# Delta-rule attention: the leaf inverses travel as diagonal blocks in one orientation, and two projections join the key product

## The chip, the cores and the metric

One core of a Trainium2 chip runs the whole program in one launch. The engines are TensorE (PE: matmuls and, as matmuls with an identity, transpositions), VectorE (DVE), ScalarE (ACT), GpSimd (POOL) and SyncE (SP), which here only issues transfers (DMAs). Each engine works through its own list in order and waits on semaphores that other engines or transfers raise. The metric is the time of one launch on the device in microseconds (us).

## The reference

Input x is 32 sequences of 256 tokens of 128 values. Four layers follow each other, each behind a layer norm and added to x: gated delta-rule attention, a feed-forward layer, a state-space layer, the feed-forward layer again. The change lies in the attention alone:

```
q, k, v = x @ Wq + bq, x @ Wk + bk, x @ Wv + bv
k = k / max(norm(k), 1e-12)
alpha, beta, gate = sigmoid(x @ Wa + ba), sigmoid(x @ Wb + bb), sigmoid(x @ Wg + bg)
for each token t:
    S = S @ (alpha_t * (I - beta_t * k_t k_t^T)) + beta_t * v_t k_t^T
    o_t = (q_t @ S) * gate_t
y = o @ Wo + bo
```

alpha and beta are one number for each token; Wa and Wb are 128x1.

## The kernel before

The recurrence is not stepped through. For each block of 128 tokens ("tile") the products of the keys, weighted by alpha and beta, make a triangular 128x128 matrix LT with ones on its diagonal, and the kernel needs its inverse in two orientations, T and its transpose R. A group is four tiles (two sequences); there are 16 groups.

**The inverse** is built in levels. The eight 16x16 blocks on the diagonal of each tile ("leaves") are inverted first, by POOL, which holds one leaf in each of 32 partitions (leafV, four tiles by eight leaves, 256 numbers each). Then PE doubles the block size three times: Z4, T4 (16 to 32), Z5, T5 (32 to 64), Z6, R6 (64 to 128), with DVE or ACT between them. Z4 needs T with the leaf inverses on the diagonal and zeros elsewhere; T4 needs the same of R.

**The journey of the leaves.** A leaf lies across 16 partitions of LT, and must come into one partition, and back. SP does it through DRAM: LT is stored whole to LT_dram; the leaves are gathered from there into leafV; POOL inverts; DVE writes the two orientations leafT and leafR (`leaf_done`); SP scatters them into T_dram and R_dram, which were filled with zeros at the start; and loads the whole of both into Tm and Rm (`T_in`, `R_in`). PE waits for `T_in` ahead of Z4 and for `R_in` ahead of T4.

**The pipeline.** A "half" h works on four groups at once: group h begins (b: projections, keys, decays, LT), group h-1 has its leaves inverted (s), group h-2 is inverted upwards (i), group h-3 ends (e: state, output, residual), and the next group is normalised (nxt). There are 19 halves; halves 3 to 15 have all parts. Every engine's list is written by hand in this order by a function called once a half (`attention_half`, for SP `leaves_half`), so that an engine which waits holds back all that stands behind in its list, of whatever group. In DVE's list the leaf result of group h-1 is written close to the end of half h, ahead of the residual of group h-3 alone.

**Names.** ab_mm, k_mm, v_mm: projections; abc: broadcasts of alpha and beta along a tile by PE transpositions into begin_bank[1]; corr and WT: products of the ending group; LTraw: LT before POOL sets its diagonal to one (`LT_done`). `mv` are the statistics of the layer norm on DVE, from which POOL makes rstd and DVE shift. In the trace "arena" holds most working tiles, "ff" holds Tm, Rm, WT and others, "bank" is PSUM.

Of the kernel before, what the change touches and what calls it, by code (L numbers as in the profile page):

```python
# [12 lines left out]
P = 128  # L13
# [3 lines left out]
STREAMS = 2  # L17
# [6 lines left out]
ROW_PAD = P + 1  # L24
SETS = 4
LEVELS = (4, 5)
LAG_INV, LAG_END = 2, 3
FF_BLOCKS = HIDDEN // P
# [28 lines left out]
def build(nc, x_in, Wq, bq, Wk, bk, Wv, bv, Wa, ba, Wb, bb, Wg, bg, Wo, bo,  # L57
# [7 lines left out]
    with ctx:  # L65
        def sb(name, shape, dt=f32):
            return ctx.enter_context(nc.sbuf_tensor(name, shape, dt))

        def sem(name):
            return ctx.enter_context(nc.semaphore(name))  # L70
# [8 lines left out]
        def pace(name):  # L79
            paced.append(sem(name))  # L80
            return paced[-1]
# [13 lines left out]
        wk_sb, wv_sb = sb("wk_sb", [P, P]), sb("wv_sb", [P, P])  # L95
        wab_sb = sb("wab_sb", [P, 2])
# [40 lines left out]
        def carver():  # L137
# [24 lines left out]
        leafV, leafR, leafT = ([sb(f"leaf{n}{u}", [leaf_rows, LEAF * LEAF]) for u in U] for n in "VRT")  # L162
        leaf_tmp = sb("leaf_tmp", [leaf_rows, LEAF * LEAF // 4])

        LT_dram = [nc.dram_tensor(f"LT_dram{u}", [GROUP_TILES, ROW_PAD, P], f32).ap() for u in U]
        T_dram = [nc.dram_tensor(f"T_dram{u}", [GROUP_TILES, ROW_PAD, P], f32).ap() for u in U]
        R_dram = [nc.dram_tensor(f"R_dram{u}", [GROUP_TILES, ROW_PAD, P], f32).ap() for u in U]

# [22 lines left out]

        first_x_in, second_x_in, rest_x_in, x_out = (sem(n) for n in ("first_x_in", "second_x_in", "rest_x_in", "x_out"))
# [8 lines left out]
        k_mm, v_mm, ab_mm, q_mm, g_mm, kT_mm, abc_mm, G_mm, w0_mm, corr_mm, WT_mm, PT_mm, OT_mm, y_mm = (  # L201
            pace(n) for n in ("k_mm", "v_mm", "ab_mm", "q_mm", "g_mm", "kT_mm", "abc_mm", "G_mm",
# [12 lines left out]
        diag_zeroed, LT_out, leaf_in, T_out, R_out, T_in, R_in = (  # L215
            sem(n) for n in ("diag_zeroed", "LT_out", "leaf_in", "T_out", "R_out", "T_in", "R_in"))
# [19 lines left out]
        def tile4(ap):  # L236
            return ap.rearrange("p (t c) -> p t c", t=GROUP_TILES)
# [20 lines left out]
        TILE_LEAF = LEAF * P + LEAF  # L258
# [17 lines left out]
        def dram_leaves(ap):  # L276

            flat = ap.rearrange("t r c -> (t r c)").rearrange("(g x) -> g x", x=TILE_LEAF)
            return flat[:, 0:LEAF * P].rearrange("g (s c) -> g s c", c=P)[:, :, 0:LEAF]

        def dram_tiles(ap):
            return ap[:, 0:P, :].rearrange("t p c -> p t c")
# [60 lines left out]
        def _(sp):  # L343
# [50 lines left out]
            sp.wait_ge(tables_in, 16)  # L394
            zeros = eye_zero[:, P:2 * P].unsqueeze(1).broadcast_to([P, GROUP_TILES, P])
            for scratch in (*T_dram, *R_dram):
                sp.dma_start(dram_tiles(scratch), zeros).then_inc(diag_zeroed, 16)
            sp.wait_ge(diag_zeroed, 16 * 2 * STREAMS)

            def leaves_half(b, s, i, e, nxt):  # L400

                if b is not None:
                    n, k = b
                    sp.wait_ge(LT_done, done(n))
                    sp.dma_start(dram_tiles(LT_dram[k % 2]), tile4(LT[k][:, 0:GROUP])).then_inc(LT_out, 16)
                if s is not None:
                    n, k = s
                    sp.wait_ge(leaf_done, done(n))
                    sp.dma_start(dram_leaves(T_dram[k % 2]), leaf_grid(leafT[k % 2][:, :])).then_inc(T_out, 16)
                    sp.dma_start(dram_leaves(R_dram[k % 2]), leaf_grid(leafR[k % 2][:, :])).then_inc(R_out, 16)  # L410
                if b is not None:
                    n, k = b
                    sp.wait_ge(LT_out, landed(n))
                    sp.wait_ge(leaf_done, done(n - 2))
                    sp.dma_start(leaf_grid(leafV[k % 2][:, :]), dram_leaves(LT_dram[k % 2])).then_inc(leaf_in, 16)
                if s is not None:
                    n, k = s
                    sp.wait_ge(R6_mm, done(n - 2))
                    sp.wait_ge(T_out, landed(n))
                    sp.dma_start(tile4(Tm[k % 2]), dram_tiles(T_dram[k % 2])).then_inc(T_in, 16)  # L420
                    sp.wait_ge(WT_mm, done(n - 2))
                    sp.wait_ge(R_out, landed(n))
                    sp.dma_start(tile4(Rm[k % 2]), dram_tiles(R_dram[k % 2])).then_inc(R_in, 16)
# [13 lines left out]
        def _(pool):  # L437
            nc.gpsimd.memset(half_neg[:, :], -0.5).then_inc(consts_set, 1)
            nc.gpsimd.memset(eps_cols[:, :], LN_EPS).then_inc(consts_set, 1)
            nc.gpsimd.memset(ones_col[:, :], 1.0).then_inc(consts_set, 1)  # L440
            nc.gpsimd.memset(dstep[:, :], 0.0).then_inc(consts_set, 1)
            pool.wait_ge(consts_set, 4)
# [311 lines left out]
        def _(dve):  # L754
# [44 lines left out]
            dve.wait_ge(consts_set, 4)  # L799
# [24 lines left out]
            def attention_half(b, s, i, e, nxt):  # L824

                if nxt is not None:
                    stats_at(*nxt)
                if b is not None:
                    n, k = b
                    dve.wait_ge(ab_mm, done(n))  # L830
                    nc.vector.tensor_tensor(tile4(ablog[k % 2]), tile4(begin_bank[1][:, 0:2 * GROUP_TILES]),
                                            per_tile(bab_row[:, :]), ALU.add).then_inc(ablog_done, 1)
                    dve.wait_ge(k_mm, done(n))
                    nc.vector.tensor_tensor(tile4(kb[k % 2]), tile4(begin_bank[0][:, :]), per_tile(bk_row[:, :]),
                                            ALU.add).then_inc(kb_done, 1)
# [43 lines left out]
                if i is not None:  # L879
                    n, k = i  # L880
                    dve.wait_ge(T4_done, done(n))
                    nc.vector.transpose(Rm[k % 2], Tm[k % 2]).then_inc(R4_done, 1)
                    masked(5, k, Z5_mm, n, W5_done)
# [284 lines left out]
        def _(pe):  # L1168
# [28 lines left out]
            def times_T(n, k, level, T_mm):  # L1197

                for t in range(GROUP_TILES):
                    last = mm(inv_bank[0][:, half_cols(t)], Rm[k % 2][:, cols(t)], Wlev[level][k % 2][:, half_cols(t)],  # L1200
                              start=True, stop=True)
                last.then_inc(T_mm, 1)

            def attention_half(b, s, i, e, nxt):

                if b is not None:
                    n, k = b
                    pe.wait_ge(xnT_done, done(n))
                    pe.wait_ge(LTraw_done, done(n - 1))
                    for t in range(GROUP_TILES):  # L1210
                        last = mm(begin_bank[1][:, 2 * t:2 * t + 2], xnT[k][:, cols(t)], wab_sb[:, :], start=True, stop=True)
                    last.then_inc(ab_mm, 1)
                    for t in range(GROUP_TILES):
                        last = mm(begin_bank[0][:, cols(t)], xnT[k][:, cols(t)], wk_sb[:, :], start=True, stop=True)
                    last.then_inc(k_mm, 1)
# [88 lines left out]
                if i is not None:  # L1304
# [3 lines left out]
                    times_T(n, k, 5, T5_mm)  # L1308
# [102 lines left out]
            pe.wait_ge(consts_set, 4)  # L1411
# [166 lines left out]
```

## Time and profile before

| What | Value |
|---|---|
| median of 3 runs | 1010.67 us (1010.19 to 1013.47) |
| the profiled execution, own time | 1009.58 us |
| its span, first to last instruction | 1007.8 us |
| mean granted clock of PE | 0.934 |
| PE busy | 867.0 us (86%) |
| DVE busy | 760.7 us (75%) |
| ACT busy | 465.6 us (46%) |
| POOL busy | 415.2 us (41%) |
| transfers | 26.35 MB, 75026 packets, 29536 of them under 512 B |

Attention takes the first third of the span, until about 354 us. The shares are means over the whole program, whose other layers have other limits; what a change in attention is worth is read from the attention's own stretch, in the order in time. A "granted clock" of 1.00 is 2.4 GHz, 0.50 is 1.2 GHz; a mean between them is a stretch with some of each.

### The profile page before, as it was taken

Reading aid. Unit: us, or ns where it says so; the run is one execution under the profiler, and the core shown is the slowest. Engines: PE = TensorE matmul, PEld = TensorE weight load, DVE = VectorE, ACT = ScalarE, POOL = GpSimd, SP = SyncE. Lnnn points to the kernel's source line nnn. Section 1 sums busy time; section 2 is a strip of 40 time slices with the busy share of each in tenths; the row PEclk is TensorE's granted clock in tenths of the full one; section 3 lists DMA queues with packets and bytes.
Section 4 is the critical chain, followed back from the end, with each engine's and each line's share of the span. In section 5 each row is a group of like instructions: output and inputs, shape, how many; then the busy total and the mean of one; then the engine's idle time right before and its main releaser. Section 6 shows DMA issues by size and latency. Waiting matters only on the chain.

```text
span 1007.8 us, 18069 instructions
## 1 busy us (share of the span) xinstructions
PE 867.0 (86%) x5410; PEld 665.4 (66%) x5410; DVE 760.7 (75%) x2030; ACT 465.6 (46%) x911; POOL 415.2 (41%) x748
## 2 busy tenths in 40 slices
PE   2589999999998789997878797878889797879998
PEld 1478888888886657774646465555556464656776
DVE  1467877777785377767898998989888989947885
ACT  2234343443433467765434344534444353426775
POOL 0456666666664022111434443534435344442121
PEclk9579999999999999997979798999979899988999
DMA  8322121211212000000000000000000000000112
GB/s 227 78 51 57 47 61 37 70 38 47 61 36 49 12 1 0 0 2 0 1 1 1 0 0 0 0 0 0 0 0 0 0 0 0 0 1 22 42 42 63
DMA packets 75026, 26.35 MB, mean 26 GB/s; under 512 B 29536, under 2 KB 74720, under 8 KB 74976
## 3 DMA queue, kind: packets, MB, share of 16 engines
q1 hardware_dynamic: 74976, 25.72, 10.0%
q8 instruction: 27, 0.44, 0.2%
q14 instruction: 23, 0.19, 0.1%
HBM read 15.23 MB, written 10.49 MB: 26 GB/s over the span
## 4 chain that ended last, share of the span: by engine, by line
PE 52%; issue 21%; DVE 8%; POOL 7%; ACT 4%; DMA 3%; POOLq 0%; ACTq 0%; DVEq 0%; SPq 0%
PE bank L1379 9%; PE bank L1359 4%; PE bank L1358 4%; PE bank L1424 3%; POOL arena L525 3%; PE bank L1200 3%; PE bank L1470 2%; PE bank L1539 2%; DMA ff<-T_dram 2%; PE bank L1524 2%; PE bank L1288 2%; PE bank L1193 2%; PE bank L1275 2%; PE bank L1256 2%; PE bank L1175 1%
## 5 line engine op out<-in xcount | busy, mean ns | idle before, releaser
L525 POOL TENSOR_TENSOR arena<-arena 128x768 f32<-128x768 f32 x64 | 115.4, 1807 | 155.6 <-DVE arena L1044 77.9
L1044 DVE TENSOR_TENSOR_SCAN arena<-bank,tab 128x256 f32<-128x256 f32 (+1 forms) x256 | 121.1, 534 | 33.6 <-PE bank L1458 32.5
L1034 DVE SCALAR_TENSOR_TENSOR arena<-bank,convw_sb,arena 128x510 f32<-128x510 f32 (+2 forms) x192 | 135.3, 732 | 1.5 <-ACT arena L688 1.5
L448 POOL TENSOR_TENSOR var_eps<-mv,eps_cols 128x4 f32<-128x4 f32 x66 | 13.1, 199 | 254.1 <-DVE mv L765 189.8
L1470 PE MATMUL bank<-arena 128*64 128x256 f32 x256 | 88.8, 432 | 29.2 <-POOL arena L525 29.2
L1379 PEld LDWEIGHTS bank<-downT,ff 128*128 128x128 f32 x768 | 89.5, 192 | 8.8 <-DVE ff L961 6.4
L1379 PE MATMUL bank<-downT,ff 128*128 128x128 f32 x768 | 91.3, 275 | 2.4 <-DVE ff L961 2.4
L659 ACT ACTIVATE ff<-bank 128x512 f32<-128x512 f32 x96 | 56.8, 591 | 58.2 <-PE bank L1359 58.2
L694 ACT ACTIVATE arena<-arena 128x512 f32<-128x512 f32 x64 | 39.8, 622 | 92.2 <-DVE arena L1034 92.1
L562 ACT ACTIVATE xn<-x_all,shift,rstd 128x128 f32 (+1 forms) x192 | 78.5, 481 | 0.1
L1424 PE MATMUL bank<-xnT,win_sb 128*128 128x512 f32 x128 | 72.2, 670 | 1.6 <-DVE arena L1034 1.6
L688 ACT ACTIVATE arena<-bank,convb_sb,convw_sb 128x512 f32<-128x512 f32 x64 | 49.7, 777 | 48.1 <-PE bank L1424 46.8
L472 POOL TENSOR_TENSOR leafV<-leafV,leaf_tmp 32x14 f32<-32x14 f32 (+6 forms) x224 | 62.2, 278 | 17.6
L451 POOL TENSOR_TENSOR rstd<-var_eps,half_neg 128x4 f32<-128x4 f32 x66 | 66.6, 1009 | 6.4 <-POOL var_eps L448 2.4
L468 POOL TENSOR_TENSOR leaf_tmp<-leafV 32x14 f32<-32x14 f32 (+6 forms) x224 | 56.2, 251 | 24.5 <-DMA leafV<-LT_dram 10.3
L961 DVE SCALAR_TENSOR_TENSOR ff<-bank,ff 128x512 f32<-128x512 f32 x96 | 64.3, 686 | 2.1 <-ACT ff L659 0.7
L819 DVE SCALAR_TENSOR_TENSOR arena<-bank,arena 128x256 f32<-128x256 f32 (+1 forms) x128 | 44.6, 410 | 26.6 <-PE bank L1275 18.4
L579 ACT ACTIVATE ff<-bank 128x256 f32<-128x256 f32 (+2 forms) x80 | 33.9, 424 | 64.6 <-PE bank L1200 35.6
L1470 PEld LDWEIGHTS bank<-arena 128*64 128x64 f32 x256 | 30.8, 148 | 40.8 <-POOL arena L525 35.5
L1472 PEld LDWEIGHTS bank<-arena 128*64 128x64 f32 x256 | 38.9, 152 | 25.0 <-issue 7.9
L1472 PE MATMUL bank<-arena 128*64 128x128 f32 x256 | 54.2, 297 | 0.0
L529 POOL TENSOR_TENSOR arena<-arena 128x512 f32<-128x512 f32 x32 | 40.6, 1270 | 31.8 <-DVE arena L1055 30.7
(166 smaller groups left out, 2023.3 us busy)
## 6 DMA issues: line engine op xcount, KB each, us to landing
LT_dram<-arena SPq DMA_DIRECT2D x16, 256.0 KB, 2.3
ff<-T_dram SPq DMA_DIRECT2D x16, 256.0 KB, 3.0
ff<-R_dram SPq DMA_DIRECT2D x16, 256.0 KB, 3.3
out<-x_all SPq DMA_DIRECT2D x8, 512.0 KB, 3.2
x_all<-in_L_attn_a_x SPq DMA_DIRECT2D x7, 512.0 KB, 7.3
x_all<-in_L_attn_a_x SPq DMA_DIRECT2D x2, 256.0 KB, 3.3
T_dram<-tab SPq DMA_DIRECT2D x2, 256.0 KB, 2.7
R_dram<-tab SPq DMA_DIRECT2D x2, 256.0 KB, 3.3
```

The costliest lines, as they stand in the source:

```text
L451: nc.gpsimd.tensor_tensor(rstd[u][:, :], var_eps[u][:, :], half_neg[:, :], ALU.pow).then_inc(rstd_done, 1)
L472: nc.gpsimd.tensor_tensor(V[:, 0:s, s + 1:LEAF], V[:, 0:s, s + 1:LEAF], prod, ALU.subtract).then_inc(leaf_step, 1)
L525: nc.gpsimd.tensor_tensor(score[h % 2][u], cb[u], hgam[h % 2][u], ALU.mult).then_inc(score_done[u], 1)
L562: last = nc.scalar.activation(xn[u][:, cols(t)], x_all[:, ds(pair * PAIR_COLS + u * GROUP + t * P, P)], ACT.Identity, scale=rstd[u][:, t:t ...
L659: nc.scalar.activation(silu_g[u][:, j, :], bank[u][(1, 3, 1)[j]][:, :], ACT.Silu, scale=DEQUANT).then_inc(silu_done[u], 1)
L961: nc.vector.scalar_tensor_tensor(hidT[u][:, j, :], bank[u][(2, 0, 2)[j]][:, :], DEQUANT, silu_g[u][:, j, :], ALU.mult, ALU.mult).then_inc( ...
L1034: nc.vector.scalar_tensor_tensor(acc, src, convw_sb[:, q, TAPS - 1 - s:TAPS - s], acc, ALU.mult, ALU.add).then_inc(tap_done[v], 1)
L1044: last = nc.vector.tensor_tensor_scan(hgam[h % 2][u][:, strip(b, c)], bank[u][(3, 0)[h % 2]][:, b * SEQ + c * P:(b + 1) * SEQ], eye_zero[: ...
L1379: last = mm(to, hidT[u][:, j, cols(t)], downT[:, j, :], start=(j == 0), stop=(j == FF_BLOCKS - 1))
L1424: mm(bank[v][(0, 3, 1, 0)[r]][:, :], win_sb[:, INNER + r * P:INNER + (r + 1) * P], xnT[v][:, :], start=True, stop=True).then_inc(conv_mm[v ...
L1470: mm(yh[:, b * SEQ:(b + 1) * SEQ], xh[:, 2 * b, :], score[h % 2][u][:, strip(b, 0)], start=True, stop=False)
L1472: last = mm(yh[:, b * SEQ + P:(b + 1) * SEQ], xh[:, 2 * b + 1, :], score[h % 2][u][:, strip(b, 1)], start=False, stop=True)
```

## The change

1. Of LT only the leaves are stored: eight transfers a group, one for each leaf position, of 16 partitions x 4 tiles x 16 numbers, into V_dram, which has leafV's own layout, so that one plain load fills leafV.
2. DVE writes one orientation, leafR. One plain store puts it in R_dram, and eight transfers bring the leaves to the diagonal of R_leaf, a new tile that POOL fills with zeros once at the start. T_dram and the zeroing of DRAM are gone.
3. The other orientation Tm is made by DVE from R_leaf, by a transposition in 32x32 blocks, as the first instruction of the half; it waits for `R_in`. Z4 waits for it (`T_done`). T4 takes R_leaf directly.
4. Wa and Wb stand behind Wk in one tile of 130 columns. One product for each tile gives k, a and b; the matmuls ab_mm are gone. Three tiles lie in begin_bank[0], the fourth in begin_bank[1], so the two bias additions become four, and abc, which overwrites begin_bank[1], waits for `kb_done` as well.

The core of the diff; the first `attention_half` in it is that of DVE, the second that of PE.

```diff
+KAB = P + 2
-        wk_sb, wv_sb = sb("wk_sb", [P, P]), sb("wv_sb", [P, P])
-        wab_sb = sb("wab_sb", [P, 2])
+        wkab_sb, wv_sb = sb("wkab_sb", [P, KAB]), sb("wv_sb", [P, P])
+        wk_sb, wab_sb = wkab_sb[:, 0:P], wkab_sb[:, P:KAB]
...
+        def leaves_at(ap, g):
+            return ap.rearrange("(t g) (r c) -> g r t c", g=LEAVES, c=LEAF)[g]
+        def on_diag(ap, g):
+            return tile4(ap[g * LEAF:(g + 1) * LEAF, :])[:, :, g * LEAF:(g + 1) * LEAF]
...
             def leaves_half(b, s, i, e, nxt):
                 if b is not None:
                     n, k = b
                     sp.wait_ge(LT_done, done(n))
-                    sp.dma_start(dram_tiles(LT_dram[k % 2]), tile4(LT[k][:, 0:GROUP])).then_inc(LT_out, 16)
+                    for g in range(LEAVES):
+                        sp.dma_start(leaves_at(V_dram[k % 2], g), on_diag(LT[k][:, 0:GROUP], g)).then_inc(V_out, 16)
                 if s is not None:
                     n, k = s
                     sp.wait_ge(leaf_done, done(n))
-                    sp.dma_start(dram_leaves(T_dram[k % 2]), leaf_grid(leafT[k % 2][:, :])).then_inc(T_out, 16)
-                    sp.dma_start(dram_leaves(R_dram[k % 2]), leaf_grid(leafR[k % 2][:, :])).then_inc(R_out, 16)
+                    sp.dma_start(R_dram[k % 2], leafR[k % 2][:, :]).then_inc(R_out, 16)
                 if b is not None:
                     n, k = b
-                    sp.wait_ge(LT_out, landed(n))
+                    sp.wait_ge(V_out, LEAVES * landed(n))
                     sp.wait_ge(leaf_done, done(n - 2))
-                    sp.dma_start(leaf_grid(leafV[k % 2][:, :]), dram_leaves(LT_dram[k % 2])).then_inc(leaf_in, 16)
+                    sp.dma_start(leafV[k % 2][:, :], V_dram[k % 2]).then_inc(leaf_in, 16)
                 if s is not None:
                     n, k = s
-                    sp.wait_ge(R6_mm, done(n - 2))
-                    sp.wait_ge(T_out, landed(n))
-                    sp.dma_start(tile4(Tm[k % 2]), dram_tiles(T_dram[k % 2])).then_inc(T_in, 16)
-                    sp.wait_ge(WT_mm, done(n - 2))
+                    sp.wait_ge(T4_mm, done(n - 2))
+                    sp.wait_ge(T_done, done(n - 2))
                     sp.wait_ge(R_out, landed(n))
-                    sp.dma_start(tile4(Rm[k % 2]), dram_tiles(R_dram[k % 2])).then_inc(R_in, 16)
+                    for g in range(LEAVES):
+                        sp.dma_start(on_diag(R_leaf[k % 2], g), leaves_at(R_dram[k % 2], g)).then_inc(R_in, 16)
...
+            for u in U:
+                nc.gpsimd.memset(R_leaf[u][:, :], 0.0).then_inc(consts_set, 1)
...
             def attention_half(b, s, i, e, nxt):
+                if i is not None:
+                    n, k = i
+                    dve.wait_ge(R_in, LEAVES * landed(n))
+                    dve.wait_ge(R6_mm, done(n - 2))
+                    nc.vector.transpose(Tm[k % 2], R_leaf[k % 2][:, :]).then_inc(T_done, 1)
                 if nxt is not None:
                     stats_at(*nxt)
...
                     n, k = s
                     dve.wait_ge(leaf_step, LEAF_STEPS * (n + 1))
-                    nc.vector.scalar_tensor_tensor(leaf_grid(leafT[k % 2][:, :]), V.rearrange("r c t -> r t c"), -1.0, eye2,
-                                                   ALU.mult, ALU.add)
...
             def attention_half(b, s, i, e, nxt):
-                    for t in range(GROUP_TILES):
-                        last = mm(begin_bank[1][:, 2 * t:2 * t + 2], xnT[k][:, cols(t)], wab_sb[:, :], start=True, stop=True)
-                    last.then_inc(ab_mm, 1)
-                    for t in range(GROUP_TILES):
-                        last = mm(begin_bank[0][:, cols(t)], xnT[k][:, cols(t)], wk_sb[:, :], start=True, stop=True)
+                    for t in (GROUP_TILES - 1, *range(GROUP_TILES - 1)):
+                        last = mm(k_and_ab[t], xnT[k][:, cols(t)], wkab_sb[:, :], start=True, stop=True)
                     last.then_inc(k_mm, 1)
...
                     pe.wait_ge(ab_done, done(n))
+                    pe.wait_ge(kb_done, done(n))
...
-                    pe.wait_ge(T_in, landed(n))
+                    pe.wait_ge(T_done, done(n))
                     times_M(n, k, 4, Z4_mm)
...
-                    pe.wait_ge(R_in, landed(n))
                     pe.wait_ge(W4_done, done(n))
-                    times_T(n, k, 4, T4_mm)
+                    times_T(n, k, 4, R_leaf, T4_mm)
```

The queue of SP in one full half, before: `arena` is LT, and `ff` stands for Tm and Rm.

```order
L405 DMA LT_dram<-arena 128x4x128 [waits LT_done]
L409 DMA T_dram<-leafT 32x16x16 [waits leaf_done]
L410 DMA R_dram<-leafR 32x16x16
L415 DMA leafV<-LT_dram 32x16x16 [waits leaf_done,LT_out]
L420 DMA ff<-T_dram 128x4x128 [waits T_out,R6_mm]
L423 DMA ff<-R_dram 128x4x128 [waits R_out,WT_mm]
```

The same place in the changed kernel:

```order
L400 DMA V_dram<-arena 16x4x16 [waits LT_done]
L400 DMA V_dram<-arena 16x4x16 x7
L404 DMA R_dram<-leafR 32x256 [waits leaf_done]
L409 DMA leafV<-V_dram 32x256 [waits leaf_done,V_out]
L416 DMA R_leaf<-R_dram 16x4x16 [waits R_out,T_done,T4_mm]
L416 DMA R_leaf<-R_dram 16x4x16 x7
```

Six issues have become eighteen; the store of the leaf result stands behind eight stores of the group that begins, and the eight loads of the result stand behind the load of leafV.

DVE from the end of one full half into the next, before (x_all is the residual of the ending group, bank_3 and bank_2 hold the products of b):

```order
L907 SCALAR_TENSOR_TENSOR leafT<-leafV,tab 32x256 [waits leaf_step]
L909 SCALAR_TENSOR_TENSOR leafR<-leafV,tab 32x256
L915 TENSOR_TENSOR x_all<-bank_1,arena 128x512 [waits xb_done,y_mm]
L774 BN_STATS stats<-x_all 128x6 x4
L777 MEMSET carrier 128x1 [waits stats_done]
L779 BN_AGGR mv<-stats 128x2 x4
L831 TENSOR_TENSOR arena<-bank_3,bab_row 128x8 [waits ab_mm]
L834 TENSOR_TENSOR arena<-bank_2,bk_row 128x512 [waits k_mm]
L786 SCALAR_TENSOR_TENSOR shift<-mv,rstd 128x4 [waits rstd_done]
```

The same place in the changed kernel:

```order
L910 SCALAR_TENSOR_TENSOR leafR<-leafV,tab 32x256 [waits leaf_step]
L916 TENSOR_TENSOR x_all<-bank_1,arena 128x512 [waits xb_done,y_mm]
L825 STREAM_TRANSPOSE ff<-R_leaf 128x512 [waits R6_mm,R_in]
L769 BN_STATS stats<-x_all 128x6 x4
L772 MEMSET carrier 128x1 [waits stats_done]
L774 BN_AGGR mv<-stats 128x2 x4
L833 TENSOR_TENSOR arena<-bank_3,bab_row 128x2 [waits k_mm]
L834 TENSOR_TENSOR arena<-bank_2,bab_row 128x6
L833 TENSOR_TENSOR arena<-bank_3,bk_row 128x128
L834 TENSOR_TENSOR arena<-bank_2,bk_row 128x384
L781 SCALAR_TENSOR_TENSOR shift<-mv,rstd 128x4 [waits rstd_done]
```

Between the instruction that writes leafR and the one that waits for its way back through DRAM (R_in) stands one other, the residual.

## Rows read from the trace of the kernel before

**Rows 1.** Steady stretch: us, busy PE, PEld, DVE, ACT, POOL, then the clock.

```profile
125.00:150.00 25.00, 24.65 (x194) 21.59 (x193) 19.04 (x57) 10.90 (x25) 14.61 (x42) 1.00 0.25 61
```

**Rows 2.** DVE in time, two halves: start us, us, line, operation, operands, count.

```profile
137.91 1.39 DVE L819 SCALAR_TENSOR_TENSOR arena<-bank,arena 128x256 f32<-128x256 f32 x4
141.51 1.28 DVE L907 SCALAR_TENSOR_TENSOR leafT<-leafV,tab 32x256 f32<-32x256 f32 x1
143.66 0.86 DVE L774 BATCH_NORM_STATS2 stats<-x_all 128x6 f32<-128x128 f32 x4
146.50 0.69 DVE L834 TENSOR_TENSOR arena<-bank,bk_row 128x512 f32<-128x512 f32 x1 [0.83 <-PE bank L1214]
147.84 0.69 DVE L842 TENSOR_TENSOR arena<-bank,bv_row 128x512 f32<-128x512 f32 x1 [0.56 <-PE bank L1229]
154.80 0.70 DVE L882 STREAM_TRANSPOSE ff<-ff 128x512 f32<-128x512 f32 x1
155.75 1.39 DVE L819 SCALAR_TENSOR_TENSOR arena<-bank,arena 128x256 f32<-128x256 f32 x4
```

**Rows 3.** PE in time, the same stretch.

```profile
144.41 1.05 PE L1211 MATMUL bank<-wab_sb,xnT 128*128 128x2 f32 x8
146.74 1.06 PE L1229 MATMUL bank<-wv_sb,xnT 128*128 128x128 f32 x8
149.70 1.16 PE L1256 MATMUL bank<-ff,arena 128*128 128x128 f32 x8 [0.17 <-DVE arena L854]
150.69 1.00 PE L1200 MATMUL bank<-ff 128*128 128x64 f32 x8
```

**Rows 4.** The DMA queue of SyncE in time, the same stretch.

```profile
140.12 0.36 SPq L405 DMA_DIRECT2D LT_dram<-arena  x1
144.09 0.43 SPq L415 DMA_DIRECT2D leafV<-LT_dram  x1
```

**Rows 5.** The DMA queue of SyncE in time, the start of the program.

```profile
2.32 0.43 SPq L354 DMA_DIRECT2D wk_sb<-in_L_attn_a_Wk  x1
8.49 0.44 SPq L354 DMA_DIRECT2D bo_row<-in_L_attn_a_bo  x1
28.13 2.46 SPq L354 DMA_DIRECT2D skip_col<-in_L_attn_b_D  x4
```

**Rows 6.** DMA issues: transfer, count, KB each, median us from issue to landing.

```profile
ff<-T_dram SPq DMA_DIRECT2D x16, 256.0 KB, 3.0
leafV<-LT_dram SPq DMA_DIRECT2D x16, 32.0 KB, 2.3
T_dram<-leafT SPq DMA_DIRECT2D x16, 32.0 KB, 1.7
R_dram<-leafR SPq DMA_DIRECT2D x16, 32.0 KB, 1.9
```

**Rows 7.** POOL in time, the steady half.

```profile
145.02 0.20 POOL L448 TENSOR_TENSOR var_eps<-mv,eps_cols 128x4 f32<-128x4 f32 x1 [2.62 <-DVE mv L779]
145.29 1.02 POOL L451 TENSOR_TENSOR rstd<-var_eps,half_neg 128x4 f32<-128x4 f32 x1
```

**Rows 8.** Stretch near the end of attention, columns as rows 1.

```profile
312.00:316.00 4.00, 3.81 (x18) 3.72 (x19) 0.47 (x2) 1.86 (x5) 3.06 (x13) 0.57 0.00 0
```

**Rows 9.** PE in time, that stretch.

```profile
312.19 1.80 PE L1256 MATMUL bank<-ff,arena 128*128 128x128 f32 x8 [1.45 <-DVE arena L854]
313.77 1.81 PE L1200 MATMUL bank<-ff 128*128 128x64 f32 x8
```

**Rows 10.** The DMA queue of SyncE in time, first group.

```profile
36.63 0.36 SPq L405 DMA_DIRECT2D LT_dram<-arena  x1
39.36 0.33 SPq L415 DMA_DIRECT2D leafV<-LT_dram  x1
```

**Rows 11.** DVE in time, end of half 15 and start of half 16.

```profile
299.80 1.39 DVE L819 SCALAR_TENSOR_TENSOR arena<-bank,arena 128x256 f32<-128x256 f32 x4
308.26 0.87 DVE L774 BATCH_NORM_STATS2 stats<-x_all 128x6 f32<-128x128 f32 x4
```

More of the change, by code:

```diff
@@ L161, in build @@
         leaf_rows = GROUP_TILES * LEAVES
-        leafV, leafR, leafT = ([sb(f"leaf{n}{u}", [leaf_rows, LEAF * LEAF]) for u in U] for n in "VRT")
+        leafV, leafR = ([sb(f"leaf{n}{u}", [leaf_rows, LEAF * LEAF]) for u in U] for n in "VR")
+        R_leaf = [sb(f"R_leaf{u}", [P, GROUP]) for u in U]
         leaf_tmp = sb("leaf_tmp", [leaf_rows, LEAF * LEAF // 4])
-        LT_dram = [nc.dram_tensor(f"LT_dram{u}", [GROUP_TILES, ROW_PAD, P], f32).ap() for u in U]
-        T_dram = [nc.dram_tensor(f"T_dram{u}", [GROUP_TILES, ROW_PAD, P], f32).ap() for u in U]
-        R_dram = [nc.dram_tensor(f"R_dram{u}", [GROUP_TILES, ROW_PAD, P], f32).ap() for u in U]
+        V_dram, R_dram = ([nc.dram_tensor(f"{n}_dram{u}", [leaf_rows, LEAF * LEAF], f32).ap() for u in U] for n in "VR")
         carve, _ = carver()
@@ L189, in build @@
         inv_bank, begin_bank, end_bank = bank[0][0:2], [bank[0][2], bank[0][3], bank[1][0]], bank[1][1:4]
+        k_and_ab = [begin_bank[0][:, t * KAB:(t + 1) * KAB] for t in range(GROUP_TILES - 1)] + [begin_bank[1][:, 0:KAB]]
         first_x_in, second_x_in, rest_x_in, x_out = (sem(n) for n in ("first_x_in", "second_x_in", "rest_x_in", "x_out"))
@@ L200, in build @@
         down_mm = pace("down_mm")
-        k_mm, v_mm, ab_mm, q_mm, g_mm, kT_mm, abc_mm, G_mm, w0_mm, corr_mm, WT_mm, PT_mm, OT_mm, y_mm = (
-            pace(n) for n in ("k_mm", "v_mm", "ab_mm", "q_mm", "g_mm", "kT_mm", "abc_mm", "G_mm",
+        k_mm, v_mm, q_mm, g_mm, kT_mm, abc_mm, G_mm, w0_mm, corr_mm, WT_mm, PT_mm, OT_mm, y_mm = (
+            pace(n) for n in ("k_mm", "v_mm", "q_mm", "g_mm", "kT_mm", "abc_mm", "G_mm",
                               "w0_mm", "corr_mm", "WT_mm", "PT_mm", "OT_mm", "y_mm"))
@@ L214, in build @@
         leaf_step, leaf_done = sem("leaf_step"), pace("leaf_done")
-        diag_zeroed, LT_out, leaf_in, T_out, R_out, T_in, R_in = (
-            sem(n) for n in ("diag_zeroed", "LT_out", "leaf_in", "T_out", "R_out", "T_in", "R_in"))
+        V_out, leaf_in, R_out, R_in = (sem(n) for n in ("V_out", "leaf_in", "R_out", "R_in"))
+        T_done = pace("T_done")
         ms_mm, out_mm, ms_done, rms_done = (pace(n) for n in ("ms_mm", "out_mm", "ms_done", "rms_done"))
@@ L392, in _ @@
                      D_skip[h:h + 1].rearrange("(a n) -> a n", a=1).partition_broadcast(HEAD_DIM)[:, 0, :], later_in)
[L394 to L398, printed above, removed]
             def leaves_half(b, s, i, e, nxt):
@@ L798, in _ @@
             dve.wait_ge(tables_in, 16)
-            dve.wait_ge(consts_set, 4)
+            dve.wait_ge(consts_set, 6)
             dve.wait_ge(attn_in, 16 * ATTN_DMAS)
@@ L829, in attention_half @@
                     n, k = b
-                    dve.wait_ge(ab_mm, done(n))
-                    nc.vector.tensor_tensor(tile4(ablog[k % 2]), tile4(begin_bank[1][:, 0:2 * GROUP_TILES]),
-                                            per_tile(bab_row[:, :]), ALU.add).then_inc(ablog_done, 1)
                     dve.wait_ge(k_mm, done(n))
-                    nc.vector.tensor_tensor(tile4(kb[k % 2]), tile4(begin_bank[0][:, :]), per_tile(bk_row[:, :]),
-                                            ALU.add).then_inc(kb_done, 1)
+                    for part, dst, bias in ((slice(P, KAB), ablog, bab_row), (slice(0, P), kb, bk_row)):
+                        three = begin_bank[0][:, 0:3 * KAB].rearrange("p (t c) -> p t c", c=KAB)[:, :, part]
+                        nc.vector.tensor_tensor(tile4(dst[k % 2])[:, 3, :], k_and_ab[3][:, part], bias[:, :], ALU.add)
+                        last = nc.vector.tensor_tensor(tile4(dst[k % 2])[:, 0:3, :], three,
+                                                       bias[:, :].unsqueeze(1).broadcast_to([P, 3, part.stop - part.start]),
+                                                       ALU.add)
+                        last.then_inc(ablog_done if dst is ablog else kb_done, 1)
                 if nxt is not None:
@@ L881, in attention_half @@
                     dve.wait_ge(T4_done, done(n))
+                    dve.wait_ge(WT_mm, done(n - 2))
                     nc.vector.transpose(Rm[k % 2], Tm[k % 2]).then_inc(R4_done, 1)
@@ L1195, in times_M, with times_T @@
                 last.then_inc(Z_mm, 1)
-            def times_T(n, k, level, T_mm):
+            def times_T(n, k, level, R_of, T_mm):
                 for t in range(GROUP_TILES):
-                    last = mm(inv_bank[0][:, half_cols(t)], Rm[k % 2][:, cols(t)], Wlev[level][k % 2][:, half_cols(t)],
+                    last = mm(inv_bank[0][:, half_cols(t)], R_of[k % 2][:, cols(t)], Wlev[level][k % 2][:, half_cols(t)],
                               start=True, stop=True)
@@ L1410, in _ @@
             pe.wait_ge(ffT_done, 5)
-            pe.wait_ge(consts_set, 4)
+            pe.wait_ge(consts_set, 6)
             pe.wait_ge(later_in, 16 * LATER_DMAS)
```

11 lines of the change are left out of this document (2 added, 9 removed).

## The prediction

> **What bounds the kernel now.** I read the table of stretches first: in a steady stretch of the attention phase TensorE (PE) is busy 24.65 us of 25.00 at a granted clock of 1.00 [rows 1]. So PE bounds the steady half, and whatever else waits there is hidden. Then the order in time of VectorE (DVE): the four gating instructions L819 that finish LT of the group that begins end at 137.91 + 1.39 = 139.30 us, and one half later at 155.75 + 1.39 = 157.14 [rows 2]. A half takes 17.84 us. I count in t, the time after such an end.
>
> PE's rows show what follows: a and b at 144.41, the value projection until 146.74 + 1.06 = 147.80, WT at 149.70 [rows 3]. On the DMA queue one store of LT goes out at 140.12 and the load of leafV at 144.09 [rows 4]. The whole journey of the leaf inverses (store, scatter, load) is fitted between the end of one half and the middle of the next, and PE, not DVE, waits for its end. The reader is to see two things: DVE starts the next half at 143.66 without asking for any transfer, and PE has projections to do meanwhile.
>
> **What the change removes.** Per half: eight PE records for a and b, 1.05 us [rows 3]; one DVE instruction leafT, 1.28 us [rows 2]; and three transfers of 256 KB give way to small ones [rows 6]. The zeroing of DRAM goes too; it lies in the start-up, where other loads run.
>
> **What it adds, off the path.** Two memsets on GpSimd (POOL) at the very start, while the loads of the weights are issued from 2.32 us on [rows 5]: nothing; if the loads did not cover them, about 1 us once. The two additions split in two each: the 128x8 and the 128x512 instruction become four; with 0.69 us for the whole [rows 2] I take 0.25 and 0.8 us. Key products of 130 columns in place of 128: under 2% of one product group, and PE will be found waiting there.
>
> **What it moves: the wait.** In half h DVE now begins with a transposition of R_leaf that waits for R_in of group h-2. But that group's leaf result is written by DVE at the end of half h-1 and leaves on the queue behind that. So the whole journey lies between two neighbouring DVE instructions. Queued behind the wait are the layer-norm statistics, the additions for a, b and k, and the value addition; PE's broadcasts of a and b, the sigmoid and the square on ScalarE, and rstd on POOL wait for those.
>
> When does R_in come? Step by step, from t = 0:
> - The first of eight stores starts at 140.12 - 139.30 = 0.82 [rows 4].
> - Issues in a row: 13 steps from 2.32 to 8.49 us, 0.475 each, whatever the size of the transfer [rows 5]. The eighth starts at 0.82 + 7 x 0.475 = 4.15 and lands 1.7 us later, as the scatter of leafT does [rows 6]: 5.85.
> - The store of R is the ninth issue, 4.62; its data is there (leafT alone was done by 142.79, t = 3.5 [rows 2]). It lands after 1.9 [rows 6]: 6.5.
> - leafV is loaded from 5.9, then the eight loads into R_leaf from 6.5; the last starts at 6.5 + 3.3 = 9.8. For its landing I take 2.0, between 1.7 and the 2.3 of leafV [rows 6]: R_in is complete at t = 11.8.
> - Transposition: 0.70, as the same shape takes at 154.80 [rows 2]: 12.5. Statistics: 143.66 to the first use of mv at 145.02 [rows 2, 7], 1.3: 13.8. Additions 1.05: k is biased at t = 14.85.
>
> Before, that addition ended at 146.50 + 0.69 = 147.19, t = 7.89 [rows 2]. It comes 7.0 us later. rstd is ready 1.3 us after its start at 145.02 (145.29 + 1.02 [rows 7]), so at 15.2, 0.35 behind k; before, the value addition started 0.65 behind k anyway (147.84 [rows 2]). So all that follows moves by 7.0 and PE's saving is lost: PE has done its projections by t = 8.5 - 1.05 = 7.45 and stands still until 14.85.
>
> **The clock.** In a half near the end, PE came out of a 1.45 us wait: WT took 1.80 us where the steady one takes 1.16, T4 1.81 for 1.00, and the granted clock over those 4 us was 0.57 of full, that is, mostly the lower level, 1.2 GHz [rows 3, 8, 9]. Behind a standstill of 7.4 us I expect the same in each half. These two groups give 0.64 + 0.81 = 1.45; as broadcasts and correction stand ahead of WT too, I take 1.6 a half, with bounds 0 (the clock stays) and 2.5.
>
> **The sum.** Each of 13 full halves (3 to 15): 7.0 + 1.6 = 8.6, together 112. Half 1: leafV, loaded at 39.36, can start only at 36.63 + 3.3 + 1.7 = 41.7 [rows 10], 2.3. Half 2 has the same wait and was slow-clocked already: 8. Half 16, without the eight stores of a new group but behind those of half 15: DVE's statistics, at 308.26, come at 299.80 + 1.39 + 11.8 + 0.7 = 313.7 [rows 11], 5.4 later. Half 17: 1.9 + 3.3 + 2.0 + 0.7 = 7.9 in place of the 1.7 + 3.0 of T [rows 6], 3.2. In all 112 + 19 = 131. The profiled execution took 1009.58, so 1140.3; it stands 1.1 below the median of the runs, 1010.67, so I say 1140.
>
> **Bounds.** Issue: a lone store took 0.36 [rows 4], four small ones 2.46, 0.615 each [rows 5]. With 0.36 and landings of 1.7, R_in is at 9.8, with 0.615 and 2.3 at 14.65: a move of 5.0 or 9.85 in place of 7.0.
>
> The row says that an issue costs 0.475 and that seven of them, 3.3 us, are about twice a landing of 1.7 [rows 5, 6]. The Trainium skill, DMA: Bandwidth & Descriptors, section Issuing engines are not separate DMA queues, says that the sequencer's time to start a DMA is usually small beside the DMA itself; taken at its word it speaks for this change, since sixteen issues would then cost little more than two. The trace does not agree for transfers this small; it would give the case "cheap issue" below.
>
> **Rivals.**
> - *Mild stall (0.17).* Issues at 0.36 and no fall of the clock: 13 x 5.0 + 5 + 1.7 + 3.4 + 1.2 = 76, 1086; with 0.475 and no fall 13 x 7.0 + 18 = 109, 1119. For it: PE kept 1.00 through many short waits [rows 1]. Against: the loss at 1.45 us of standstill [rows 8, 9].
> - *Queue backs up (0.13).* Issues at 0.615 and landings of 2.3, clock fallen: 13 x (9.85 + 1.6) + 29 = 178, 1188. For it: the four small loads at 28.13 [rows 5]; against: fourteen loads at 0.475.
> - *Cheap issue (0.06).* Issue time next to nothing: the R store goes at t = 3.4, lands 5.3, R_leaf is in at 7.1, a move of 2.2: 13 x 2.2 + 5 = 34, 1043. Against: no row on the queue shows issues closer than 0.36.
> - *The wait is covered, and it is faster (0.04).* PE gets its 1.05 back in 16 halves, 17 us: 993. This decides only if R_in is there by t = 4.4, when DVE comes to it (143.66 [rows 2]); but the leaf result it carries is ready at about 3.4 and one store and one load alone take 3.6. That half of the bias addition's place is free (DVE waits for PE before it) shifts the point to 5.8, still too early.
>
> **How the numbers follow.** My forecast, the stall with the fallen clock, has 0.60; alone it lies between 1115 and 1165. The range takes in mild and backed-up queue and leaves out the last two rivals and the outer ends: 1090 to 1188. What a measurement can tell from no change is about 0.3%, 3 us. Only the covered case is faster, most of its 0.04; a cancellation within 3 us gets 0.01; all else is slower: 0.02, 0.01, 0.97.
>
> **What would show it.** In the changed profile: DVE idle 6 to 9 us ahead of the new transposition, put down to the DMA R_leaf<-R_dram, in 16 halves; halves of 25 to 28 us; eight issues each at about 0.475 on the queue, R_in some 11.8 us behind the last LT gating; PE idle some 7 us ahead of the broadcasts, then rows of WT near 1.8; the feed-forward and state-space phases unchanged. I am wrong if the issues come much closer or further apart, if the queue's landings stretch, or if the clock stays at 2.4 GHz behind the gap.

## The result and the profile after

The changed kernel takes 1139.34 us (median of 4 runs, 1137.11 to 1140.69) against 1010.43 of the kernel before beside it: 1.127 times as long, interval 1.123 to 1.131. The forecast was 1140. The profiled execution took 1138.39 us, span 1136.5; mean clock of PE 0.887 (before 0.934). DMA traffic halved, from 26.35 to 13.25 MB, and the time did not gain by it.

From the page of the changed kernel, two of the costliest groups: out<-in, shapes, count | busy us, mean ns | idle time ahead of them and what ended it.

```profile
L1234 PE MATMUL bank<-tab,arena 128*128 128x128 f32 x64 | 17.4, 427 | 108.4 <-DVE arena L834 106.5
L825 DVE STREAM_TRANSPOSE ff<-R_leaf 128x512 f32<-128x512 f32 x16 | 11.4, 711 | 114.9 <-DMA R_leaf<-R_dram 114.9
```

DVE stands for 114.9 us ahead of the 16 transpositions, 7.2 each. PE, which had no idle time to speak of [rows 1], stands for 108.4 us ahead of abc (L1234), because abc waits for the addition to k (L834), which stands behind the transposition in DVE's list.

One half in time. First the queue, the answer to [rows 4]; x8 is a row of eight issues, 3.59 us from the first to the end of the last.

```profile
212.62 3.59 SPq L400 DMA_DIRECT2D V_dram<-arena  x8
216.26 0.42 SPq L404 DMA_DIRECT2D R_dram<-leafR  x1
217.26 0.31 SPq L409 DMA_DIRECT2D leafV<-V_dram  x1
219.73 3.60 SPq L416 DMA_DIRECT2D R_leaf<-R_dram  x8
```

Then DVE, the answer to [rows 2].

```profile
210.41 1.40 DVE L814 SCALAR_TENSOR_TENSOR arena<-bank,arena 128x256 f32<-128x256 f32 x4
214.01 1.18 DVE L910 SCALAR_TENSOR_TENSOR leafR<-leafV,tab 32x256 f32<-32x256 f32 x1
224.57 0.71 DVE L825 STREAM_TRANSPOSE ff<-R_leaf 128x512 f32<-128x512 f32 x1 [8.33 <-DMA R_leaf<-R_dram]
226.68 0.55 DVE L834 TENSOR_TENSOR arena<-bank,bk_row 128x384 f32<-128x384 f32 x1
```

Then PE, the answer to [rows 3].

```profile
218.35 1.06 PE L1227 MATMUL bank<-wv_sb,xnT 128*128 128x128 f32 x8
227.38 1.09 PE L1234 MATMUL bank<-tab,arena 128*128 128x128 f32 x4 [7.97 <-DVE arena L834]
230.71 2.02 PE L1255 MATMUL bank<-ff,arena 128*128 128x128 f32 x8
232.52 1.11 PE L1201 MATMUL bank<-ff,R_leaf 128*128 128x64 f32 x8
```

And three stretches of that half, columns as rows 1.

```profile
212.00:219.00 7.00, 7.00 (x55) 5.35 (x54) 3.17 (x5) 2.43 (x5) 2.67 (x6) 1.00 0.11 16
227.00:232.00 5.00, 4.62 (x22) 4.66 (x23) 3.16 (x9) 2.36 (x6) 4.37 (x12) 0.50 0.00 0
232.00:248.00 16.00, 14.68 (x108) 12.52 (x107) 8.60 (x19) 4.61 (x9) 6.62 (x21) 0.98 0.04 7
```

Counted from the end of the gating at 211.81, the transposition starts at t = 12.76 and k is biased at 15.42. PE comes out of a standstill of 8 us at the lower clock level: granted clock 0.50, 1.2 GHz, over the 5 us from 227. The next half comes 27.27 us later, in place of 17.84.

Landings, the answer to [rows 6]: the small transfers land a little sooner than those before did, but there are eighteen issues a half.

```profile
V_dram<-arena SPq DMA_DIRECT2D x128, 4.0 KB, 1.4
R_leaf<-R_dram SPq DMA_DIRECT2D x128, 4.0 KB, 1.6
R_dram<-leafR SPq DMA_DIRECT2D x16, 32.0 KB, 1.6
```

### The profile page after: what moved, and what is told of

It is laid out like the page before. It is cut to its first block, busy times and chain, and to the rows that moved or that the text cites. A ratio compares the mean times of both kernels' runs of the same rounds, so it can differ in the third digit from the quotient of the medians.

```text
span 1136.5 us, 18050 instructions
## 1 busy us (share of the span) xinstructions
PE 884.2 (78%) x5282; PEld 683.7 (60%) x5282; DVE 765.4 (67%) x2062; ACT 466.9 (41%) x911; POOL 415.3 (37%) x750
## 2 busy tenths in 40 slices
DMA packets 44242, 13.25 MB, mean 12 GB/s; under 512 B 24352, under 2 KB 43936, under 8 KB 44192
## 4 chain that ended last, share of the span: by engine, by line
PE 43%; issue 20%; DVE 10%; SPq 8%; POOL 7%; DMA 5%; ACT 3%; POOLq 0%; ACTq 0%; DVEq 0%
PE bank L1377 8%; SPq L400 4%; SPq L416 4%; PE bank L1357 3%; PE bank L1356 3%; PE bank L1194 3%; PE bank L1422 3%; POOL arena L520 3%; DMA R_dram<-leafR 3%; PE bank L1468 2%; PE bank L1537 2%; DMA R_leaf<-R_dram 2%; PE bank L1255 2%; PE bank L1522 2%; PE bank L1273 2%
## 5 line engine op out<-in xcount | busy, mean ns | idle before, releaser
L1234 PE MATMUL bank<-tab,arena 128*128 128x128 f32 x64 | 17.4, 427 | 108.4 <-DVE arena L834 106.5
L825 DVE STREAM_TRANSPOSE ff<-R_leaf 128x512 f32<-128x512 f32 x16 | 11.4, 711 | 114.9 <-DMA R_leaf<-R_dram 114.9
L1234 PEld LDWEIGHTS bank<-tab,arena 128*128 128x128 f32 x64 | 11.4, 216 | 111.1 <-ACT arena L582 111.1
L467 POOL TENSOR_TENSOR leafV<-leafV,leaf_tmp 32x14 f32<-32x14 f32 (+6 forms) x224 | 62.5, 279 | 17.6
L1468 PEld LDWEIGHTS bank<-arena 128*64 128x64 f32 x256 | 30.7, 147 | 40.3 <-POOL arena L520 35.0
```

What stands on the lines that cost most here:

```text
L467: nc.gpsimd.tensor_tensor(V[:, 0:s, s + 1:LEAF], V[:, 0:s, s + 1:LEAF], prod, ALU.subtract).then_inc(leaf_step, 1)
L1468: mm(yh[:, b * SEQ:(b + 1) * SEQ], xh[:, 2 * b, :], score[h % 2][u][:, strip(b, 0)], start=True, stop=False)
```

## The experiments

The theory: the round trip of R (one store behind eight, eight loads behind that) stands between two neighbouring instructions of DVE; the wait costs its length, and the fallen clock comes on top. The rivals: the merged product, the transfers' landings in place of their issues, or the clock alone.

**One part alone: the projections appended, the leaves as before.** The edit, shortened:

```
-for t: mm(begin_bank[1][:, 2t:2t+2], xnT, wab); for t: mm(begin_bank[0][:, cols(t)], xnT, wk)
+for t: mm(k_and_ab[t], xnT, wkab)          # the additions and abc's wait as in the change
```

> The kernel before with the second part of the change alone: a and b appended to the key weights; the leaf inverses travel as before. My theory: in this kernel PE has no long wait at that place, so the 1.05 us of the removed matmuls come back in part; T, which lands some 8.6 us after the last LT gating, then becomes the last thing Z4 waits for in some halves, so 0.5 to 0.9 us a half, 1000 to 1004 us. Rival A, all of it comes back: 16 x 1.05 = 17 us, 993. Rival B, the wait of the broadcasts for the biased k and the two additional instructions eat it: 1008 to 1013.

Measured: 1008.23 us, ratio 0.998 (0.997 to 1.000): no gain that can be told, and above the 1000 to 1004 of the theory. It is the figure of rival B, but not by its cause: PE's waits ahead of abc stay under 1 us in sum. In its waits (us, times, longest; 60 to 330 us) PE stands more often in front of the first product with Tm:

```profile
PEld bank L1198 <- DMA ff<-T_dram: 11.8, 15, 2.5
PE bank L1198 <- DMA ff<-T_dram: 8.7, 13, 2.3
```

In the kernel before:

```profile
PE bank L1193 <- DMA ff<-T_dram: 4.0, 7, 1.2
```

PE starts earlier and waits for T; the 1.05 us it no longer works are partly spent there. Where T's way is undisturbed, most of the gain is there: from 197 to 300 us six halves, counted from one R store to the next, take 17.0 to 17.2 us in place of 17.84. In the seven halves before, a code load (one packet of queue q8, taken up below) starts 0.2 us ahead of the store of T to 2.3 us behind it, and they take 17.2 to 17.9. This is read from one execution and was not tried alone.

**The other part alone: the leaves, without the merged product.**

> The changed kernel with the projections undone (a and b by matmuls of their own again, two additions instead of four); the leaves travel as in the change. My theory: PE stands still behind these matmuls anyway, so the time is that of the changed kernel, 1136 to 1143 us. Rival, the merged product is part of the loss (longer product, additional wait for k): 5 to 15 us less than the changed kernel; or its gain is in the changed kernel already: 10 to 17 us more.

Measured: 1130.11 us (1125.82 to 1134.46), ratio 1.118 (1.114 to 1.123). So the leaves make nearly all of the loss; without the merged product the kernel is 9 us shorter. That is the figure of the first rival; where the 9 us come from is taken up below.

**The wait moved down.** The transposition, with its wait, goes from the head of DVE's half to just ahead of the subtraction from v.

> The changed kernel with the transposition of R_leaf, and so the wait for R_in, moved down in VectorE's list to just ahead of the subtraction that follows the correction product; the transfers are the same. My theory (the place of the wait is what costs): statistics, additions and keys run while the transfers fly; Z4 then waits for T until some 13 us after the last LT gating instead of 9.2, so WT comes about 4 us later than in the kernel before, plus 1 to 1.5 us of the lower clock: 13 x 5.3 + 13 = 82, 1080 to 1100. Rival (the transfers or the lower clock alone cost the time, not what stands behind the wait): 1130 to 1143.

Measured: 1096.34 us, ratio 1.087 (1.083 to 1.091), as expected. From the groups of its page:

```profile
L1194 PE MATMUL bank<-ff,arena 128*128 128x64 f32 x256 | 46.6, 343 | 70.8 <-DVE ff L851 70.8
```

PE now does abc and the correction first, and stands in front of Z4 (L1194), 4.4 us a half in place of 6.8. The place of the wait in DVE's list is worth 43 us; the journey itself is still too long.

**The clock.** 14 products of 256 columns, whose result nobody reads, stand ahead of abc, so that PE works in the gap.

```
 # with the numbers put in for the names
+if b is not None and i is not None:
+    for _ in range(14): mm(inv_bank[1][:, 256:512], ident, tab[:, 0:256])
```

> The changed kernel with 14 additional matmuls of 128x256 (an identity against a table, into a part of a PSUM bank that nobody reads), about 6.0 us, placed in PE's list right after the value projection in each full half, where PE stands still. It computes the same output and adds work. My theory: the granted clock stays at 1.00 behind the gap, broadcasts, correction, Z4 and WT take half as long as in the changed kernel, a half loses 1.5 to 2 us, 1108 to 1120. Rival (the lower clock is hidden behind VectorE and GpSimd): no change, 1136 to 1143. Rival (the additional matmuls are themselves in the way): above 1143.

Measured: 1117.12 us, ratio 1.107 (1.103 to 1.111). PE's clock between 60 and 330 us (the third number from the end) in the changed kernel, then with PE kept busy:

```profile
60.00:330.00 270.00, 189.06 (x1244) 167.65 (x1244) 140.18 (x396) 73.84 (x159) 113.87 (x330) 0.80 0.04 6
60.00:330.00 270.00, 251.03 (x1669) 217.04 (x1668) 153.86 (x433) 81.18 (x175) 125.50 (x363) 0.97 0.04 7
```

DVE still waits 113.0 us for R. So the fallen clock costs about 22 us of the 129, and the wait the rest.

**Fewer issues.** Two edits apart (shortened), then both together with the late place of the wait.

```
 # V whole: LT stored in one issue, leafV gathered from it as before the change
-for g in range(8): sp.dma_start(leaves_at(V_dram, g), on_diag(LT, g))
+sp.dma_start(dram_tiles(LT_dram), tile4(LT))
 # one load: R into 64 columns, spread by DVE with a block mask
-for g in range(8): sp.dma_start(on_diag(R_leaf, g), leaves_at(R_dram, g))
+sp.dma_start(R_part, R_dram.rearrange("(t g) (r c) -> (g r) t c", g=8, c=16))
+nc.vector.tensor_tensor(R_leaf, R_part broadcast over g, leaf_mask broadcast over t, mult)
```

> The changed kernel with the matrix stored whole in one issue and the diagonal blocks gathered from it by one load, as before the change; R's side stays as it is (one store, eight loads). Seven issues of 0.45 us go from ahead of the R store. Theory by the trace: leafR ends 3.4 us after the matrix, the R store went 4.45 us after it, so only 1 us of the 3.2 us is to be had: about 1.0 us in each of 15 halves and a little clock, 1118 to 1127 us. Rival (the V stores hold back the R store by their full 3.2 us, as the prediction's sum has it): 1085 to 1100 us. Rival (the 256 KB store slows the R store beside it): 1134 to 1142 us.

Measured: 1113.37 us, ratio 1.101 (1.097 to 1.106). That is 5 us below the theory's range, and far above the first rival's. The wait for R falls from 114.9 to 92.6 us, 1.4 a half, where theory gave 1.0 and the first rival 3.2; the part above 1.0 is found below. The R store now goes out 2.6 us behind the store of LT, as soon as leafR is there, in place of 3.6: the V stores held it back by 1 us only.

> The changed kernel with the eight loads of R made one: a load of 32 KB into a compact tile of 64 columns, which VectorE then spreads onto the diagonal by a product with a block mask (one more instruction of about 0.6 us in front of the transposition). Seven issues of 0.45 us go from behind the R store, 3.2 us; back come 0.6 us of VectorE and up to 0.7 us of a longer landing (2.3 us for a gather of 32 KB in 64-byte pieces against 1.6 us). Theory (the serial issues are the stall): 1.9 to 2.6 us less in each of 15 halves, and a little clock: 1092 to 1111 us. Rival (the landing of the last transfer and not the issues sets the end, all eight overlap): 1132 to 1142 us.

Measured: 1099.13 us, ratio 1.089 (1.085 to 1.093), within the theory's range.

```profile
L829 DVE TENSOR_TENSOR R_leaf<-R_part,leaf_mask 128x512 f32<-128x512 f32 x16 | 11.1, 693 | 64.7 <-DMA R_part<-R_dram 64.7
```

The wait is 50 us shorter, 3.1 a half, of which the spread takes 0.69 back. The same 32 KB in one issue arrive some 3 us sooner than in eight, so it is the row of issues and not the landing that sets the end.

> Both of these edits together, and the spread and the transposition moved down to just ahead of the subtraction from v in VectorE's program. SP issues four transfers in a half in place of eighteen. R should land about 7.3 us after the matrix (store issued at 3.5, 0.4 and 1.3 us to land, load 0.4 and 2.0 us), before VectorE comes to it. Theory (the loss is issues and the place of the wait, nothing else): the stall is gone and the time is that of before within 1 per cent, 998 to 1015 us. Rival (the serial way out and back itself is too long for the half, or the merged product and the extra work of VectorE cost): 1025 to 1065 us.

Measured: 1053.13 us, ratio 1.041 (1.037 to 1.045): the rival's figure. DVE no longer waits for R at all (0.5 us in sum), and yet 43 us are lost. PE waits in DVE's place. DVE in time:

```profile
203.06 0.69 DVE L865 TENSOR_TENSOR R_leaf<-R_part,leaf_mask 128x512 f32<-128x512 f32 x1
203.78 0.71 DVE L871 STREAM_TRANSPOSE ff<-R_leaf 128x512 f32<-128x512 f32 x1
```

PE in time, the same half:

```profile
201.87 0.61 PE L1263 MATMUL bank<-arena 128*128 128x128 f32 x4
204.55 1.10 PE L1214 MATMUL bank<-ff,arena 128*128 128x64 f32 x8 [2.07 <-DVE ff L871]
```

DVE takes R up too late: R lands near 201, and additions, reduction and maximum stand ahead of the spread. The half is 20.5 us. My theory was half right; what it left out is that T has to be made on DVE, not only to arrive.

**R earlier, and taken up where it arrives.** To the kernel with few issues come four changes of order and no other work:

```
 POOL  leaf steps 13 and 14 ahead of the select on LT's diagonal, in place of behind it
 DVE   leafR ahead of the level-5 transposes, in place of behind them
 SP    load of R ahead of the load of leafV
 DVE   spread behind the statistics, transposition behind the addition to k   (first version)
 DVE   spread and transposition both behind the addition to k                 (second version)
```

> The kernel with few issues, whose remaining stall is TensorE's wait for the transposition (2.1 us in the steady half read, between the correction and the first product with Tm). Here leafR leaves earlier: GpSimd does its last four leaf instructions ahead of the diagonal's select (it sat idle for 3.6 us ahead of that), VectorE makes leafR ahead of the level-5 transposes in place of after them, SP loads R ahead of leafV; the spread comes after the statistics, the transposition after the addition to k. R should land about 5 us after the matrix in place of 7. Theory (the way of R starts too late and VectorE takes it up too late, nothing else is lost): TensorE no longer waits, the half goes to 17 to 18 us, the time to 985 to 1012 us. Rival (spread and transposition in front of the chain from the sum of squares to the next products cost their 1.4 us in each half): 1015 to 1035 us. Rival (R lands late, and the wait stands in front of the statistics' successors as in the change): above 1053 us.

> As the one before, but spread and transposition both behind the addition to k, 1.2 us later in VectorE's program: safer if R lands late, and T later by 0.7 us if it lands in time. Theory: within 10 us of the one before, on the slower side by up to 0.7 us in each of 15 halves if R lands in time there, and faster where R lands late: 990 to 1025 us.

Measured: 1009.51 us, ratio 0.9995 (0.997 to 1.002), and 1006.40 us, ratio 0.998 (0.995 to 1.001). Both are within what was expected, and not to be told from the kernel before: the whole loss is gone. The changes of order were made together and not tried apart. From the second version in time, first DVE:

```profile
199.76 0.68 DVE L849 TENSOR_TENSOR R_leaf<-R_part,leaf_mask 128x512 f32<-128x512 f32 x1
```

and PE:

```profile
203.01 1.16 PE L1275 MATMUL bank<-ff,arena 128*128 128x128 f32 x8 [0.66 <-DVE arena L876]
```

The spread starts without a wait; what PE waits for is the subtraction from v (L876), behind 1.4 us of spread and transposition. So this version pays on DVE for what it saves on PE, and its steady half is 17.8 us as before. In the first version the halves from 199 to 304 us take 17.4 to 17.6 us, but those before them, from 52 us on, 17.1 to 20.3. Neither beats the kernel before by a measurable amount.

**Where the 9 us to the leaves alone come from.** In five of the changed kernel's halves the R store landed late: 2.5 to 3.1 us lie between the end of its issue and the first load behind it, in place of 1.2. The changed kernel's DMA by queue in 4 us around a late store (from 216): packets, MB, share; then us from issue to landing.

```profile
q8 instruction: 1, 0.02, 1.4%
...
R_dram<-leafR SPq DMA_DIRECT2D x1, 32.0 KB, 3.4
```

The same around a timely store (from 349), where this is the only queue.

```profile
q1 hardware_dynamic: 496, 0.09, 11.2%
...
R_dram<-leafR SPq DMA_DIRECT2D x1, 32.0 KB, 1.6
```

In the late half a code load (queue q8, one packet of 16 KB) runs beside the store; in the timely one there is none. Two kernels move PE's program on by some places; the first by 48 tiny products at its head, the second by 64 semaphore increments.

> The changed kernel with 48 tiny products (2 columns each) ahead of TensorE's first transposition, so that every later instruction of TensorE stands 96 places further on. In the profile of the changed kernel the R store landed 2.5 to 3.1 us after its issue in the five halves in which a 16 KB packet of an instruction queue started beside it, and 1.2 us in those in which none did; in leaves alone none did. Theory (the 9 us between the whole change and the leaves alone are code loads that fall on the R store): the packets move off the store, the R store waits go back to 1.2 us, and the time falls to 1127 to 1134 us. Rival (the merged product itself costs them, by its additions and the later sigmoid): 1136 to 1142 us, whatever the landings do.

> The same question as in the code shifted by products, without their 18 us at the start: 64 semaphore increments, which wait for nothing, stand at the head of TensorE's program, where it is idle until 18.7 us anyway, so all its later instructions stand 64 places further on. In that run the late R stores (2 us and more) moved from the halves 3 to 8 to the halves 8 to 14, again each with a 16 KB packet of instruction queue q8 within 0.6 us of the store's issue, and the time without the 18.4 us was 1141.5 us. Theory (late stores are code loads beside them and make the 9 us to the leaves alone): the packets now start some 6 us ahead of the stores, at most two halves have a store that lands later than 2 us, and the time is 1126 to 1133 us. Rival (the 9 us are the merged product's): the stores land in time and the time stays at 1136 to 1142 us.

Measured: 1159.95 and 1139.94 us. Taken by the total, the theory missed both times; the first time lies outside the rival's range too, the second within it. But neither prefix was free: PE's first transposition came at 38.98 and 28.44 us in place of 18.66. Read from the first R store to the last, which leaves the prefix out (a measure chosen afterwards, one execution of each), the attention took 389.8 us in the changed kernel, 391.2 with the products, 383.5 with the increments and 378.1 with the leaves alone. With the products the late stores moved from the halves at 136 to 244 us to those at 334 to 444; with the increments the q8 packets start 4.7 to 12.6 us off the stores and no store is late on their account (one of 1.9 us has packets of queue q14 beside it). So about 6 us of the difference went with code loads beside the store. Some 5 us remain, 0.35 a half. They fit abc's second wait: abc starts 2.8 us behind the transposition in the changed kernel (170.35 to 173.15) and 2.2 with the leaves alone (165.06 to 167.29), where it needs the sigmoid only. PE's clock between 60 and 330 us, 0.87 with the leaves alone and 0.82 with the increments, would fit as well. This last part is argued from the traces and was not tried alone.

Late stores fall differently in each kernel and so stand in the differences above: three each in the kernels with PE kept busy, with V whole and with one load, in place of five. From one R store to the next, the last pair left out, the changed kernel takes 25.7 us where the first of the two landed in time. With V whole that stretch takes 24.7 us, the 1.0 of the theory; with PE kept busy 24.1, so 1.6 for the clock; with one load 23.7, so 2.0 for the row of issues, the spread already paid. What those kernels gained beyond this is in part that fewer stores were late.

## Why the prediction was right

- **The mechanism** held in each step: 16 waits of DVE put down to R, queued behind them the statistics and the additions, PE done with its projections at t = 7.6 (forecast 7.45) and standing for 8.0 us in the half shown, where the store was late, and 6.5 in a half where it was not (7.4).
- **The journey.** Issues took 0.45 us each (0.475), landings 1.6 for the R store (1.9) and 1.6 for the loads (2.0). Without a code load beside it R is taken up at t = 10.94 (343.20 + 1.39 to 355.53), with one at 12.76; the forecast 11.8 lay between, because its issues and landings were too long and it knew of no late store. k is biased at 13.6 or 15.4 (14.85).
- **The sum.** Halves 3 to 15 became 8.46 us longer each, 110 together (forecast 8.6 and 112), half 1 by 2.2 (2.3), half 2 by 7.1 (8), half 16 by 5.4 (5.4). The ends were mis-sized: half 17 lost 1.9 (3.2), half 18 lost 3.5 (0), as PE there ran below 2.4 GHz: the 1.16 us of WT took 1.93 us at 471.49, at a granted clock of 0.55 from 471 to 478. Attention ends at 484.12 in place of 354.08 us, 130 later; the rest of the program is 1.3 us shorter.
- **Luck.** That the forecast came within 1 us is luck; the mechanism and the range are not. The five halves with a late store took 26.4 to 27.3 us, the others about 25.7; from these rows I estimate 6 to 7 us for a cause that the prediction did not have, and its issues and landings, which were too long (t = 11.8 for 10.94), made up for it. The ends and the rest of the program, off by 1 to 4 us each, cancel likewise.
- **A slip.** The lower bound left the store of R at 1.9 us; with the 1.7 named there, R_in comes at 9.6 and the move is 4.8 in place of 5.0, which changes no rival.
- **The clock** at 1.6 us a half: keeping PE busy gave 22 us, 1.4 in each of 16 halves, and 1.6 in halves without a late store.
- **The rival "cheap issue"** is out: one issue in place of eight made the kernel 40 us faster, of which some 2.0 us a half are the issues themselves. The Trainium skill, DMA: Bandwidth & Descriptors, section Issuing engines are not separate DMA queues, holds the issue to be usually small beside the DMA; here eight issues of 4 KB took 3.6 us and a landing 1.6, so the measurement decides against it for transfers of this size.
- **What it got only half:** the V stores were counted as seven issues ahead of R. The sum was right, as leafR's time was in it; but the queue held R back by 1 us, since leafR itself came at t = 3.4.

## What to carry over

A transfer is judged by when its data is made and when the next instruction in some engine's list needs it. Bytes saved were worth nothing here: storing the 256 KB of LT whole again made the kernel 26 us faster, while issues in a row were paid one by one, 0.45 us each. A wait at the head of an in-order list stalls all that stands behind. Put it where the data arrives: at the head it cost 43 us more than further down, and too far down PE waited in DVE's place. Send the data off as early as its own inputs allow: here order, with fewer issues, took back 130 us. When a wait disappears, look which engine's wait has taken its place before calling the cause found.

## What the runs showed of the hardware

A code load can make a data transfer late. In 24 halves of seven traces (the changed kernel, the wait moved down, PE kept busy, code shifted by products, V whole, one load, few issues) the R store took 2.5 to 3.5 us from the end of its issue to the first load behind it, in place of 1.2. In each of them a q8 packet of 16 KB started 0.1 to 1.4 us behind the end of the issue, a wider spread than the 0.6 us of the last expectation. Of three more halves with a packet so placed, two had a store that took 2.0 and 2.1 us, and one was not touched. That the packets moved when PE's program was moved on shows whose code it is. The kernel before has it too: four halves with a q8 packet 0.4 to 3.1 us behind the start of the T store take 18.1 to 18.3 us, its steady ones 17.8. The Trainium skill, Runtime: NRT & Kernel Launch, section Instruction fetch mechanics, says that engines refill their code in 16 KiB blocks by a queue of their own, at a cost that is mostly hidden; here the store beside it paid for them.

And a prefix is not free on an engine that the profile shows idle, as the last expectation took it to be: 64 semaphore increments delayed PE's start by 9.8 us, 0.15 each. In the changed kernel PE already works through 116 such increments, from 0.83 to 18.46 us, before its first transposition at 18.66; the data for that, xn, is ready at 9.14.
